# GpSimd takes nine of the 32 tiles of a quantised matmul's input

## The edit

Nine of the 32 tiles (`POOL_Q`) go to GpSimd. It works in two passes over each tile: the first multiplies by the scale and adds 1.5 x 2^23 in place, which rounds the f32, the second subtracts that constant, clamps at zero and writes the bf16 operand of the product. ScalarE skips these tiles, and VectorE's clamp of a half leaves them out. TensorE waits for GpSimd's tiles through a semaphore of its own (`c_gq`), and so does ScalarE before the first exponential of the attention. In TensorE's order the first half of block 1's product stands in front of block 0's turn back, and in VectorE's order the scaling of block 0 in front of the clamp of block 1's second half. The normalisation of block 0 on GpSimd stands between its second passes for blocks 2 and 3.

```diff
--- before.py
+++ after.py
@@ -49,6 +49,7 @@
 NQ = H * HD // P
 UNITS = 10
 DVE_INT = ((0, 1, 2), (0, 4), (0, 4), ())
+POOL_Q = ((7,), (3, 7), (3, 7), (2, 3, 6, 7))
 LN_EPS = 1e-5
 Q_EPS = 1e-8
 RN = 1.5 * 2.0 ** 23
@@ -236,6 +237,7 @@
         b_ia, b_iv, b_T, b_xq, b_xqa, b_xqT = (sem("b_ia"), sem("b_iv"), sem("b_T"), sem("b_xq"), sem("b_xqa"),
                                                ring("act", "b_xqT", 2))
         b_mm, b_h = sem("b_mm"), ring("dve", "b_h", 2)
+        c_gr, c_gq = sem("c_gr"), sem("c_gq")
         c_rn, c_rnd, c_hq, c_x2 = sem("c_rn"), sem("c_rnd"), ring("dve", "c_hq", 4), sem("c_x2")
         c_mm, c_y, c_back = ring("pe", "c_mm", 2 * DC), sem("c_y"), sem("c_back")
         q_mm, q_ok, q_bo = ring("pe", "q_mm"), sem("q_ok"), sem("q_bo")
@@ -295,7 +297,11 @@
         def converted(blk, half, by_dve):
 
             return sum((m in DVE_INT[b]) == by_dve for b in range(blk + 1) for m in range(FC)
-                       if b < blk or m < FC // 2 * (half + 1))
+                       if m not in POOL_Q[b] and (b < blk or m < FC // 2 * (half + 1)))
+
+        def pool_tiles(blk, half):
+
+            return sum(b < blk or m < FC // 2 * (half + 1) for b in range(blk + 1) for m in POOL_Q[b])
 
         def tiles(blk, j=0, n=1):
 
@@ -688,6 +694,8 @@
                 if half == 0 and blk > 1:
                     pe.wait_ge(c_x2, blk - 1)
                 pe.wait_ge(c_hq, done(c_hq, 2 * blk + half + 1))
+                if pool_tiles(blk, half):
+                    pe.wait_ge(c_gq, pool_tiles(blk, half))
                 for m in range(FC // 2 * half, FC // 2 * (half + 1)):
                     for c in range(DC):
                         last = mm(bank(out_banks(blk) + c, TB), w2qT[:, m, c * P:(c + 1) * P], hq[:, blk % 2, m, :],
@@ -859,8 +867,8 @@
 
             second(0, 0)
             second(0, 1)
+            second(1, 0)
             back(0)
-            second(1, 0)
             second(1, 1)
             second(2, 0)
             back(1)
@@ -1081,7 +1089,7 @@
                 for m in range(FC):
                     if m % (FC // 2) == 0:
                         act.wait_ge(c_hq, done(c_hq, 2 * (blk - 2) + 2 * m // FC + 1))
-                    if m not in DVE_INT[blk]:
+                    if m not in DVE_INT[blk] + POOL_Q[blk]:
                         nc.scalar.activation(hqi[blk % 2][:, m, :], hid[:, m, TB * blk:TB * (blk + 1)], ACT.Copy,
                                              scale=sc2[:, m:m + 1]).then_inc(c_rn, 1)
 
@@ -1162,6 +1170,7 @@
                 xn_hi(i, 0)
             for g in range(NQ):
                 query_copy(g, 0)
+            act.wait_ge(c_gq, pool_tiles(NBLK - 1, 1))
             exp(0, 0)
             exp(1, 0)
             apply(0, 1)
@@ -1306,7 +1315,33 @@
                     wqh[:, k, :].bitcast(F32).rearrange("p (g f) -> p g f", f=GF), ALU.subtract).then_inc(wq_lo, 1)
 
             pool.wait_ge(s_in_ok, 1)
-            for blk in range(NBLK):
+            def rounded(blk):
+
+                for m in POOL_Q[blk]:
+                    h = hid[:, m, TB * blk:TB * (blk + 1)]
+                    nc.gpsimd.tensor_scalar(h, h, sc2[:, m:m + 1], RN, ALU.mult, ALU.add).then_inc(c_gr, 1)
+
+            def hidden_quantised(blk):
+
+                if blk > 1:
+                    pool.wait_ge(c_mm, done(c_mm, DC * (blk - 1)))
+                pool.wait_ge(c_gr, pool_tiles(blk, 1))
+                for m in POOL_Q[blk]:
+                    nc.gpsimd.tensor_scalar(hq[:, blk % 2, m, :], hid[:, m, TB * blk:TB * (blk + 1)], -RN, 0.0, ALU.add,
+                                            ALU.max).then_inc(c_gq, 1)
+
+            pool.wait_ge(s_hid_ok, 1)
+            pool.wait_ge(w_T, 2)
+            rounded(0)
+            hidden_quantised(0)
+            rounded(1)
+            hidden_quantised(1)
+            rounded(2)
+            rounded(3)
+            hidden_quantised(2)
+            norm_rstd(pool, LN[2], 0)
+            hidden_quantised(3)
+            for blk in range(1, NBLK):
                 norm_rstd(pool, LN[2], blk)
 
             pool.wait_ge(c_x2, NBLK)
@@ -1538,7 +1573,7 @@
                 dve.wait_ge(c_rnd, converted(blk, half, True))
                 dve.wait_ge(c_rn, converted(blk, half, False))
                 dve.wait_ge(c_mm, done(c_mm, DC * (blk - 1)))
-                ms = slice(FC // 2 * half, FC // 2 * (half + 1))
+                ms = slice(FC // 2 * half, FC // 2 * (half + 1) - sum(m // (FC // 2) == half for m in POOL_Q[blk]))
                 nc.vector.tensor_scalar(hq[:, blk % 2, ms, :], hqi[blk % 2][:, ms, :], 0.0, None, ALU.max
                                         ).then_inc(c_hq, 1)
 
@@ -1643,8 +1678,8 @@
             link(nc.vector.tensor_scalar(bqc[:], bqc[:], sc[:, 5:6], RN, ALU.mult, ALU.add))
             link(nc.vector.tensor_scalar(bqc[:], bqc[:], -RN, None, ALU.add))
             quantised(1, 0)
+            scaled(0)
             quantised(1, 1)
-            scaled(0)
             quantised(2, 0)
             added(0)
             stats2(0)
```

## What the kernel has to compute

```python
def quant_act_uint8(x):
    s = jax.lax.stop_gradient(jnp.maximum(jnp.max(x), EPS)) / 255.0
    q = jnp.clip(jnp.round(x / s), 0.0, 255.0) * s
    return (_ste(x, q), s)
...
    h = jax.nn.relu(quant_linear(x, w1, b1))
    return quant_linear(h, w2, b2)      # the second quantised product
```

## The kernel as it stood

| | before |
|---|---|
| time, median of 3 | 278.64 us (278.47 to 279.55) |
| the profiled execution | 279.48 us, span 277.7 us |
| busy: TensorE, VectorE, ScalarE, GpSimd | 245.9, 185.9, 160.7, 52.5 us |
| mean granted TensorE clock, share of full speed | 0.974 |

### One profiled run, no edit

How to read it: one execution, slowest core, us unless ns; L and a number is a source line. 1 busy time by engine, 2 the same in 40 slices (tenths; PEclk the granted TensorE clock), 3 DMA queues, 4 the chain that set the end, 5 groups by cost and what they waited for, 6 DMA issues and landing times.

```text
span 277.7 us, 4789 instructions
## 1 busy us (share of the span) xinstructions
PE 245.9 (89%) x1714; PEld 151.5 (55%) x1714; DVE 185.9 (67%) x432; ACT 160.7 (58%) x266; POOL 52.5 (19%) x98
## 2 busy tenths in 40 slices
PE   6979988669887599969999999997779999999993
PEld 2667866433233256343554455353367687878882
DVE  1776898788997769998987887799731312424044
ACT  1256545489026983977985886766631775552420
POOL 4175989600000011400500200200200020000000
PEclk9999999957999989999999999999999999999999
DMA  7993990000000000000000000000000000200204
GB/s 214 344 342 90 266 304 27 2 0 0 0 2 0 0 1 0 2 0 2 4 0 0 2 1 2 0 2 0 0 2 0 1 0 2 77 0 2 76 0 153
DMA packets 11827, 13.35 MB, mean 48 GB/s; under 512 B 2740, under 2 KB 10804, under 8 KB 11572
## 3 DMA queue, kind: packets, MB, share of 16 engines
q1 hardware_dynamic: 11804, 13.05, 15.6%
HBM read 10.95 MB, written 2.10 MB: 47 GB/s over the span
## 4 chain that ended last, share of the span: by engine, by line
PE 39%; ACT 4%; DVE 4%; issue 4%; DVEq 0%; ACTq 0%
PE ps L905 15%; PE ps L915 5%; PE ps L737 4%; PE ps L767 3%; PE ps L803 3%; PE ps L715 2%; PE ps L779 2%; ACT big L1115 2%; ACT stage L335 1%; PE ps L345 1%; PE ps L750 1%; DVE big L1589 1%; PE ps L727 1%; PE ps L787 1%; PE ps L795 1%
## 5 line engine op out<-in xcount | busy, mean ns | idle before, releaser
L1576 DVE SCALAR_TENSOR_TENSOR big<-big,mask 128x1024 f32<-128x1024 f32 x40 | 48.6, 1240 | 5.0 <-ACT big L1115 4.9
L1115 ACT ACTIVATE big<-ps,shift_c 128x1024 f32<-128x1024 f32 x40 | 43.6, 1115 | 11.4 <-PE ps L737 10.0
L1201 ACT ACTIVATE big<-ps,b1e 128x512 fp8e4<-128x512 f32 x32 | 21.8, 686 | 28.8 <-PE ps L905 28.8
L905 PE MATMUL ps<-big_r,w1eh 128*128 128x512 f32 x128 | 35.8, 401 | 1.5 <-DVE big_r L1683 1.5
L325 POOL TENSOR_TENSOR nmean<-mv,minus 128x4 f32<-128x4 f32 x12 | 2.4, 200 | 155.9 <-DVE mv L317 155.9
L905 PEld LDWEIGHTS ps<-big_r,w1eh 128*128 128x128 f32 x128 | 23.4, 188 | 6.4 <-issue 1.7
L1683 DVE TENSOR_TENSOR big_r<-ps,big_r 128x256 fp32r<-128x256 f32 (+1 forms) x16 | 6.1, 419 | 22.8 <-ACT big_r L1195 22.8
L1512 DVE TENSOR_SCALAR_CACHE_REDUCE big<-ps,b1i 128x1024 f32<-128x1024 f32 x16 | 19.7, 1281 | 2.2 <-PE ps L649 2.2
L649 PE MATMUL ps<-r 128*128 128x512 bf16 x64 | 18.4, 428 | 3.2 <-DVE big L1512 2.0
L1693 DVE TENSOR_TENSOR big<-ps,big 128x256 f16<-128x256 f32 x16 | 6.8, 424 | 21.1 <-PE ps L915 20.3
L905 PE MATMUL ps<-big_r,w1el 128*128 128x512 f32 x64 | 20.2, 396 | 0.0
(11 more groups left out here) (182 smaller groups left out, 443.7 us busy)
## 6 DMA issues: line engine op xcount, KB each, us to landing
x_sb<-x SPq DMA_DIRECT2D x4, 512.0 KB, 7.4
big<-w SPq DMA_DIRECT2D x2, 1024.0 KB, 9.5
out<-r SPq DMA_DIRECT2D x4, 512.0 KB, 3.0
big<-maskT SPq DMA_DIRECT2D x1, 1024.0 KB
big<-w_1T SPq DMA_DIRECT2D x1, 1024.0 KB, 13.5
w1e_sb<-w_1T SPq DMA_DIRECT2D x1, 1024.0 KB, 13.4
big<-maskT SPq DMA_DIRECT2D x4, 208.0 KB
wq_sb<-wq1T SPq DMA_DIRECT2D x1, 512.0 KB
```

The costliest lines, as they stand in the source:

```text
L905: last = mm(bank(2 + m % 4, TB), w[:, k, m * P:(m + 1) * P], xn3T[:, r, k, bass.ds(TB * blk, TB)], start=(n == 0), stop=(n == len(terms) - 1))
L1115: nc.scalar.activation(es[:, u], ps[:, 2 * (u % 2):2 * (u % 2) + 2, :], ACT.Exp, scale=HD ** -0.5, bias=shift_c[:]).then_inc(t_exp, 1)
L1201: nc.scalar.activation(h8[:, blk % 2, m, :], ps[:, 2 + m % 4, :], ACT.Relu, bias=b1e[:, m:m + 1], saturate=False).then_inc(f_h8, 1)
L1576: nc.vector.scalar_tensor_tensor(out=es[:, u], in0=es[:, u], scalar=CAP, in1=mask[:, 1 if u < 2 else 0, TB * blk:TB * (blk + 1)].unsqueeze ...
```

## Measured

Run time went up by 1.2%.

The changed kernel takes 282.53 us (median of 6, 281.39 to 283.51) against 279.06 us for the kernel before in the same comparison: ratio 1.0122, 95% interval 1.0104 to 1.0139, by which it is 3.4 us slower. The time lies 0.3 us from the forecast; what makes it is only about half what the prediction named.

A forecast was written before the change was run, and what follows sets the result against it. ScalarE's conversions set the pace, but VectorE, held by GpSimd's passes, would delay block 0's scaling and, in series, the start of attention: 278.6 + 3.6 = 282.2 us, range 277.0 to 285.2.

The forecast's parts named there:

- the relief of ScalarE: Before block 0's normalisation: nine of ScalarE's 25 conversions leave, 5.6 us; with independent engines the normalisation could start 1.7 us earlier.
- That VectorE would be held: In the changed stage: VectorE's SBUF operations wait for GpSimd passes beside them, as 128x16 operations at 0.57 and 0.55 us suggested.
- By how much: Ahead of block 0's scaling: eleven to fourteen VectorE operations lose 5.5 to 7 us, 2 to 2.5 returns; scaling 3 to 4.5 later.
- GpSimd's work: On GpSimd in the changed stage: 18 passes of 128x512 at 0.60 us each, about 11 us.
- The other side: VectorE's conversions overlap GpSimd's passes, so the shorter ScalarE chain counts: 276.9 us; any faster outcome was given 0.22.

## Review

### Why the prediction was right about the time and half right about the cause

**The main cause: GpSimd's passes undo the relief of ScalarE in two places, by holding VectorE back (3.5 us) and by late, slow second passes that stand in front of the normalisation in GpSimd's queue, and that TensorE waits for as well (2.4 us).** Three comparisons give the account. With all passes cut to 16 columns the kernel took 0.9911 of the time before. With only the second passes of blocks 2 and 3 cut, which leaves VectorE held as in the changed kernel up to the normalisation and frees the queue, it took 1.0036. The changed kernel took 1.0122. The steps, at 279.1 us, are -2.5 us for the relief and the new order, +3.5 for the passes beside VectorE, +2.4 for the late passes, each give or take 0.7 to 0.9 by the intervals; together +3.4. The traces show where the time goes. From ScalarE's first conversion to its first cast of the normalised rows it is 18.44 us before, 15.82 with all passes cut, 18.57 with the late ones cut, 21.21 in the changed kernel: steps of -2.6, +2.75 and +2.6, so the two costs are about equal. What follows that cast takes 173.5 to 173.7 us in all four.

**That VectorE would be held: right.** The prediction read it from two small VectorE operations that ended with a GpSimd pass beside them. Three conversions of VectorE took 2.06 us in the changed kernel and 1.33 with the passes cut. Scaling a product out of PSUM took 1.52 and 1.53 us, and the statistics 1.41 in both, beside running passes in the changed kernel. The Trainium skill ("GPSIMD Engine Reference", key points) says that GpSimd shares its SBUF interfaces with VectorE, with contention for VectorE instructions in a 2-port mode or with two SBUF inputs. The trace agrees as far as it goes: the reads of PSUM are unhurt, conversions from SBUF to SBUF are held, and the statistics, which read SBUF too, are not; no row shows the mode of an instruction.

**By how much: wrong.** The failed step is the term "If each waits for one pass, the eleven to fourteen operations ahead of the scaling lose about 0.5 us each, 5.5 to 7 us", with 2 to 2.5 us given back by shorter clamps and waits that go, and so the scaling 3 to 4.5 us later (these bounds give 3 to 5). It started 1.05 us later (0.8 counted from ScalarE's first conversion). The thirteen operations lost 2.6 us against the kernel with the passes cut, 0.2 each, and the waits that went, with the shorter clamps, gave back 1.85. Not each operation waits for one pass, and the slow second passes are part of the reason: with the second pass made a multiply and add of 0.66 us the scaling did start 2.7 us later than before on the same count, near the forecast. The clamp of 128x2048 took 0.69 us beside a second pass of 2.13 us, as before, and 1.07 beside quick ones.

**GpSimd's work: wrong, and it made about half of what the passes cost.** The prediction took 0.60 us a pass, 11 us in all, from a pass that multiplies and adds. The second pass adds and takes a maximum, and has a median of 1.92 us; the 18 passes took 25.1 us. They were still running when the statistics of block 0 came at 100.99, so GpSimd's part of the normalisation, queued behind two of them, began at 103.56. TensorE waited 3.1 us for the first of the two, and still 1.4 with the late passes cut. The prediction never asked what else GpSimd had to do in that stretch. The Trainium skill ("GPSIMD Engine Reference", section 4.1) calls one-input elementwise work on GpSimd roughly line-rate. VectorE's own conversion of a 128x512 tile took 0.48 us before; the multiply-and-add pass of 0.66 us is in its neighbourhood, the pass with a maximum at 1.92 is not, and the measurement decides.

**Why the sum still came out at 282.2: luck.** The delay of the scaling was put about 2.8 us too large (3.6 against 0.8), and a delay of 2.4 us in GpSimd's queue was left out; the two errors nearly cancel. The two costs also stand in for each other: a cheap second pass frees the queue, but then VectorE is held more, and the kernel took 282.16 us, no gain.

**The other side, 276.9 us if the engines overlapped:** not what happened, but nearly its price. With the passes cut to 16 columns the kernel took 276.64 us, 2.5 us less than before by the ratio: its normalisation starts 1.7 us earlier, counted from ScalarE's first conversion, as forecast, and the first cast follows it 0.9 us sooner. The new order alone, with no tile on GpSimd, gives 0.95 us (278.27), by that same 0.9 us: it fills a TensorE gap of 3.21 us, the granted clock from 94 to 98 us is 1.00 and no longer 0.75, and TensorE no longer comes late to the normalised rows. With the nine tiles on GpSimd the order brings nothing that can be told from the noise: without it the kernel took 282.09 us.

**Settled and open.** The two costs, 3.5 and 2.4 us, are measured. The 3.5 us belong to the nine first passes and the three early second passes together; they were not parted. Nor were the 2.4 us between the normalisation's wait and TensorE's: in the changed kernel's trace the next step needs both, TensorE is free at 105.85, and the normalised rows come from 105.05 to 107.13. The cast follows the normalisation without a gap there, so the normalisation was the later one, by little. TensorE's lateness has a second part: behind its wait the granted clock is 0.50 from 104 to 106 us, its lower level, and the turn back of block 1 takes 1.91 us against 1.09 with the late passes cut, where the clock is 1.00. Quick second passes for the late blocks alone, with slow early ones, were not tried.

### What to carry to other kernels

Before work is moved to an idle engine, list what that engine must still deliver in the same stretch, and when: here GpSimd's part of a normalisation, about 1.4 us on the critical path, waited 2.6 us behind two passes. Price a pass by a row with the same two operations, not only the same shape. And where GpSimd and VectorE work side by side in SBUF, look which VectorE operations are held (here conversions, clamps and two-column operations, but not the statistics): they can take back the relief of a third engine, and a quicker pass may only move the cost from one to the other.

### What the runs showed of the hardware

- The same 128x512 pass from f32 to bf16 on GpSimd takes a median of 0.66 us as multiply and add and 1.92 us as add and maximum, in either order of these two. Every quick pass here begins with a multiply, so whether it is the maximum or the lack of a multiply that makes a pass slow was not tried.
- Beside quick passes in sequence, VectorE operations of two columns took 0.64 to 0.66 us each, about one pass; beside a slow pass two of the three took 0.22 and 0.23, as with GpSimd idle, and the third 0.62 where it took 0.17. A clamp of 0.69 us ran unhurt within a slow pass of 2.13 us: a slow pass holds VectorE less than its length.
